# Attention chunks' chains moved between engines and steps, and the last chunk's division and output product put in front of slot 0

**Trace summary.** How to read it: one execution, slowest core, us unless ns; L and a number is a source line. 1 busy time by engine, 2 the same in 40 slices (tenths; PEclk the granted TensorE clock), 3 DMA queues, 4 the chain that set the end, 5 groups by cost and what they waited for, 6 DMA issues and landing times.

```text
span 633.1 us, 11781 instructions
## 1 busy us (share of the span) xinstructions
PE 513.0 (81%) x3865; PEld 289.6 (46%) x3865; DVE 418.6 (66%) x998; ACT 323.2 (51%) x563; POOL 258.3 (41%) x284
## 2 busy tenths in 40 slices
PE   2999966799999999987756787888889427759991
PEld 2533333577776555543312323322422126758990
DVE  6898937889999745586872986967124005755664
ACT  0878976569998001100451554447576316635660
POOL 3000004034445403132455885798123733375552
PEclk9999985899999899986886889978989859887996
DMA  8999953000100420117962211000302334448764
GB/s 316 406 421 422 377 171 124 18 19 18 34 17 1 97 49 0 38 37 159 86 131 70 70 46 25 1 1 1 80 24 78 127 101 147 133 132 259 212 198 148
DMA packets 52917, 75.92 MB, mean 120 GB/s; under 512 B 12512, under 2 KB 46352, under 8 KB 48512
## 3 DMA queue, kind: packets, MB, share of 16 engines
q1 hardware_dynamic: 49136, 70.34, 36.6%
q0 software_dynamic: 2272, 4.69, 2.1%
q10 hardware_dynamic: 1456, 0.22, 0.2%
HBM read 61.72 MB, written 11.12 MB: 115 GB/s over the span
## 4 chain that ended last, share of the span: by engine, by line
PE 45%; DVE 16%; issue 6%; ACT 5%; DMA 4%; POOL 4%; SPq 1%; POOLq 0%; DVEq 0%; ACTq 0%
PE ps L1451 8%; DVE A L2278 6%; PE ps L1379 6%; PE ps L1362 5%; PE ps L1729 5%; PE ps L1628 4%; PE ps L1620 3%; POOL slots_in L951 3%; PE ps L1528 3%; PE ps L1752 3%; PE ps L1476 2%; ACT A L1184 1%; DMA A<-R 1%; DMA slots_in<-R,A 1%; PE ps L1618 1%
## 5 line engine op out<-in xcount | busy, mean ns | idle before, releaser
L2278 DVE TENSOR_REDUCE A<-ps 128x1 f32<-128x512 f32 (+3 forms) x160 | 86.4, 601 | 20.0 <-PE ps L1528 19.3
L911 POOL TENSOR_TENSOR G<-G,A 128x1024 f32<-128x1024 f32 (+3 forms) x40 | 74.1, 1877 | 31.1 <-ACT A L1184 31.0
L1184 ACT ACTIVATE A<-ps 128x1024 f32<-128x1024 f32 (+3 forms) x80 | 67.2, 889 | 33.7 <-PE ps L1620 33.5
L1451 PE MATMUL ps<-A,G 128*128 128x512 f32 x128 | 60.9, 608 | 0.0
L1285 PE MATMUL ps<-R,G 128*128 128x512 f32 x128 | 59.2, 605 | 0.9 <-DVE G L1830 0.8
L1528 PE MATMUL ps<-A 96*128 96x512 f16 (+3 forms) x160 | 53.2, 394 | 7.1 <-DVE A L2278 4.8
L1379 PE MATMUL ps<-R 128*128 128x128 f16 x768 | 49.6, 223 | 6.4 <-DVE x L1950 4.2
L1379 PEld LDWEIGHTS ps<-R 128*128 128x128 f16 x768 | 46.6, 100 | 14.0 <-issue 5.0
L1047 ACT ACTIVATE R<-ps,b 128x512 f32<-128x512 f32 x64 | 43.9, 686 | 16.5 <-PE ps L1362 14.2
L1620 PE MATMUL ps<-A 97*128 97x512 f16 (+3 forms) x160 | 45.0, 381 | 8.0 <-ACT A L1184 8.0
L1729 PE MATMUL ps<-A 128*128 128x128 f16 (+1 forms) x702 | 50.4, 231 | 0.0
(11 more groups left out here) (291 smaller groups left out, 945.0 us busy)
## 6 DMA issues: line engine op xcount, KB each, us to landing
A<-in_adj_t SPq DMA_DIRECT2D x16, 1024.0 KB, 14.0
A<-w_split SPq DMA_DIRECT2D x39, 341.0 KB, 3.9
R<-in_adj_in SPq DMA_DIRECT2D x7, 1024.0 KB, 8.6
xn<-in_adj_in SPq DMA_DIRECT2D x5, 1024.0 KB, 12.9
xT<-in_adj_in SPq DMA_DIRECT2D x4, 1024.0 KB, 12.6
A<-in_f_w SPq DMA_DIRECT2D x16, 170.5 KB
w_split<-A SPq DMA_DIRECT2D x8, 341.0 KB, 4.7
slots_in<-R SPq DMA_DIRECT2D x1, 2496.0 KB, 18.5
```

The source lines that it names most:

```text
L911: pool.tensor_tensor(total, total, probabilities(n, pair)[:, :, t0:CW], ALU.add).then_inc(s_sum, 1)
L1184: act.activation(probabilities(n, pair)[:, :, t0:CW], ps[:, 2 * pair:2 * pair + 2, t0:CW], ACT.Exp, scale=1.0 / (SQ * SQ * float(HD) ** 0. ...
L1451: last = pe.matmul(ps[:, c % 2, :], G[:, j, :], A[:, j, CW * c:CW * c + CW], start=(j == 0 and c > 0), stop=(j == NT - 1), skip_group_chec ...
L2278: dve.reduce_max(pm[:, h, t % TPC, b:b + 1], ps[:, bank, 0:width], AX_X).then_inc(s_rmf, 1)
```

**Starting point.**

- median of 3 runs (lowest to highest): 638.47 us (637.99 to 639.18)
- the profiled execution's own time: 634.87 us
- its span: 633.1 us
- TensorE products, busy: 513.0 us, 81%
- VectorE, busy: 418.6 us, 66%
- ScalarE, busy: 323.2 us, 51%
- GpSimd, busy: 258.3 us, 41%

**Computes.**

```python
x = x + _L0_gnn_ref(_layernorm(x, axis=-1), adj, adj, ...)
x = x + _L0_ffn_ref(_layernorm(x, axis=-1)[None], ...)[0]
x = x + _L1_gnn_ref(_layernorm(x, axis=-1), adj, L1_gnn_w)
x = x + _L1_ffn_ref(_layernorm(x, axis=-1)[None], ...)[0]
# _L1_ffn_ref, 4 heads of 32, 2 key heads, 8 experts of 341, 2 chosen:
h = _rmsnorm(x, ln1_w)
...
scores = jnp.where(causal[None, None], scores, jnp.float32(-1e+30))
att = jax.nn.softmax(scores, axis=-1)
y = jnp.einsum('bhts,bhsd->bhtd', att, v).transpose(0, 2, 1, 3).reshape(Bx, Tx, Cx)
x = x + y @ wo.T
flat = _rmsnorm(x, ln2_w).reshape(-1, Cx)
probs = jax.nn.softmax(flat @ router_w.T, axis=-1)
tp, ti = jax.lax.top_k(probs, TOPK)
...
for e in range(NE):
    hh = jax.nn.silu(flat @ w1[e].T) * (flat @ w3[e].T)
    out = out + weights[:, e:e + 1] * (hh @ w2[e].T)
return x + out.reshape(Bx, Tx, Cx)
```

**Change tried.** Chunk 0's chain stays in chunk 1's steps, but its mean squares are taken by VectorE from bn_stats (mean squared plus variance) in place of ScalarE's squares, and the scaled rows and the first float16 part of "tr" move from ScalarE to VectorE, for chunks 0 to 2. Chunk 1's chain moves from the beginning of chunk 2's steps to their end and into chunk 3's, beside chunk 2's chain. The last chunk's "dt", "db", "out", squares and scaled rows go from slots 0 to 3 in front of slot 0 on all three engines; its squares stay on ScalarE, its scaled rows go to VectorE. Its "tr" and "logit" go from slots 4 and 5 to 0 and 1, "rank" from slot 8 to 4, and its routing steps from slots 6 to 11 to slots 2 to 7. GpSimd's root for chunk 1 goes behind the sums of all chunks. GpSimd's order behind that is kept.

```diff
@@ -496,12 +496,12 @@
         behind = {(0, 0): [("elu", 3), ("t", 2)], (0, 1): [("stat", 3)], (0, 2): [("rows1", 3)], (0, 3): [("t", 3)]}
 
 
-        chain_units = {(1, 1): [("dt", 0)], (1, 2): [("db", 0)], (1, 3): [("out", 0)], (1, 4): [("sq", 0), ("ms", 0)],
+        chain_units = {(1, 1): [("dt", 0)], (1, 2): [("db", 0)], (1, 3): [("out", 0), ("stats", 0)],
                        (1, 6): [("rows", 0)], (1, 7): [("tr", 0), ("rows2", 0)],
-                       (2, 0): [("logit", 0)], (2, 1): [("dt", 1)], (2, 2): [("db", 1)], (2, 3): [("out", 1)],
-                       (2, 4): [("sq", 1), ("ms", 1)], (2, 6): [("rows", 1)], (2, 7): [("tr", 1)], (2, 8): [("rows2", 1), ("logit", 1)],
-                       (3, 0): [("dt", 2)], (3, 1): [("db", 2)], (3, 2): [("out", 2), ("sq", 2), ("ms", 2)], (3, 3): [("rows", 2)],
-                       (3, 4): [("tr", 2)], (3, 5): [("logit", 2), ("choose", 0), ("rows2", 2)], (3, 6): [("exp", 0)],
+                       (2, 0): [("logit", 0)], (2, 7): [("dt", 1)], (2, 8): [("db", 1)],
+                       (3, 0): [("dt", 2), ("out", 1), ("db", 2)], (3, 1): [("out", 2), ("stats", 1), ("stats", 2)],
+                       (3, 2): [("rows", 1), ("rows", 2)], (3, 4): [("tr", 1), ("tr", 2)],
+                       (3, 5): [("logit", 1), ("logit", 2), ("choose", 0), ("rows2", 1), ("rows2", 2)], (3, 6): [("exp", 0)],
                        (3, 7): [("rank", 0)]}
         units_at = {}
         unit_no = {}
@@ -567,8 +567,8 @@
         PREPARE_AT = {(0, 1): 0, (0, 2): 1, (0, 3): 2, (1, 2): 3, (1, 5): 4, (2, 4): 5, (2, 8): 6, (3, 4): 7}
         OUT_FIRST = 8
         LOW_AT = {(0, 1): 0, (0, 2): 1, (1, 0): 2, (1, 2): 3, (1, 5): 4}
-        STEPS_AT = {6: (0, 7), 7: (7, CHOSEN), 8: (CHOSEN, WEIGHED), 9: (WEIGHED, 31), 10: (31, POSITIONED[1]),
-                    11: (POSITIONED[1], ROUTE_STEPS[1])}
+        STEPS_AT = {2: (0, 5), 3: (5, CHOSEN), 4: (CHOSEN, WEIGHED), 5: (WEIGHED, 31), 6: (31, POSITIONED[1]),
+                    7: (POSITIONED[1], ROUTE_STEPS[1])}
 
         block = ctx.enter_context(nc.Block())
 
@@ -938,8 +938,8 @@
                     rows_root(NC - 1)
                 if turn and (c, turn) in LOW_AT:
                     low_weights(LOW_AT[(c, turn)])
-                if (c, turn) in ((1, 5), (2, 5)):
-                    router_root(c - 1)
+                if (c, turn) == (1, 5):
+                    router_root(0)
                 if (c, turn) == (1, 2):
                     pool.wait_ge(s_hn, NC)
                     pool.wait_ge(s_kr, NC)
@@ -962,6 +962,7 @@
 
             low_weights(5)
             low_weights(6)
+            router_root(1)
             router_root(2)
             for c in range(NC - 1):
                 residual(c)
@@ -1133,18 +1134,18 @@
                 act.wait_ge(s_rm, unit_no[("tr", c)] + 1)
                 act.activation(th[:, CW * c:CW * c + CW], ps[:, unit_bank[("tr", c)], :], ACT.Copy, scale=SX).then_inc(s_thi, 1)
 
-            def router_rows(c, which):
-
-                if which == 0:
-                    act.wait_ge(s_r2, c + 1)
-                if (c, which) == (0, 0):
+            def second_router_rows(c):
+
+                act.wait_ge(s_r2, c + 1)
+                if c == 0:
                     act.wait_ge(s_kr, NC)
                 for t in range(TPC * c, TPC * c + TPC):
-                    last = act.activation(row_of(which, t)[:, 0:D], xn[:, t, :], ACT.Copy, scale=rd[:, t:t + 1])
-                last.then_inc(s_fn2 if which else s_fn, 1)
-
-            def row_squares(c):
-
+                    last = act.activation(second_rows[:, t, 0:D], xn[:, t, :], ACT.Copy, scale=rd[:, t:t + 1])
+                last.then_inc(s_fn2, 1)
+
+            def row_squares():
+
+                c = NC - 1
                 act.wait_ge(s_rmf, unit_no[("out", c)] + 1)
                 for q in range(TPC):
                     t = TPC * c + q
@@ -1184,24 +1185,18 @@
                     act.activation(probabilities(n, pair)[:, :, t0:CW], ps[:, 2 * pair:2 * pair + 2, t0:CW], ACT.Exp,
                                    scale=1.0 / (SQ * SQ * float(HD) ** 0.5)).then_inc(s_p, 1)
                 for what in units_at[(c, j)]:
-                    if what[0] == "tr":
-                        high_of_rows(what[1])
                     if what[0] == "t":
                         act.wait_ge(s_rm, unit_no[what] + 1)
                         act.activation(th[:, CW * what[1]:CW * what[1] + CW], ps[:, unit_bank[what], :], ACT.Copy,
                                        scale=SX).then_inc(s_thi, 1)
-                    if what[0] == "rows":
-                        router_rows(what[1], 0)
                     if what[0] == "rows2":
-                        router_rows(what[1], 1)
+                        second_router_rows(what[1])
                     if what[0] == "elu":
                         elu_exp(what[1])
                     if what[0] == "qsum":
                         high_queries(what[1])
                     if what[0] == "ksum":
                         high_keys(what[1])
-                    if what[0] == "sq":
-                        row_squares(what[1])
                     if what[0] == "exp":
                         router_exp(0, TILES[0])
                 turn = n - 2 * c * (c + 1)
@@ -1233,17 +1228,14 @@
                 act.wait_ge(s_y1, n + 1)
                 act.activation(slot_out(n), ps[:, Y_BANK + n % 2, 0:P], ACT.Copy, scale=slot_rows(n)[:, D:D + 1]).then_inc(s_yc, 1)
 
+            row_squares()
             slot_high(0)
             for k in range(SLOTS):
+                if k == 1:
+                    high_of_rows(NC - 1)
                 if k + 1 < SLOTS:
                     slot_high(k + 1)
-                if k == 2:
-                    row_squares(NC - 1)
                 if k == 3:
-                    router_rows(NC - 1, 0)
-                if k == 5:
-                    high_of_rows(NC - 1)
-                if k == 7:
                     router_exp(1, TILES[1])
                 if k >= 3:
                     copy_output(k - 3)
@@ -1755,23 +1747,19 @@
                         i += 1
                 last.then_inc(s_y1, 1)
 
+            for what in ("dt", "db", "out"):
+                unit((what, NC - 1))
             slot_transpose(0)
             for k in range(SLOTS + 2):
                 if k + 1 < SLOTS:
                     slot_transpose(k + 1)
-                if k == 0:
-                    unit(("dt", NC - 1))
                 if k < SLOTS:
                     hidden1(k)
                 if k == 0:
-                    unit(("db", NC - 1))
+                    unit(("tr", NC - 1))
                 if k == 1:
-                    unit(("out", NC - 1))
+                    unit(("logit", NC - 1))
                 if k == 4:
-                    unit(("tr", NC - 1))
-                if k == 5:
-                    unit(("logit", NC - 1))
-                if k == 8:
                     unit(("rank", 1))
                 if k >= 2:
                     output1(k - 2)
@@ -2299,11 +2287,16 @@
                 elif what[0] == "db":
                     c = what[1]
                     dve.tensor_tensor(yT[:, c, :], ps[:, bank, :], o_sb[c], ALU.mult).then_inc(s_rmf, 1)
-                elif what[0] == "ms":
-                    mean_square(what[1])
+                elif what[0] == "stats":
+                    row_statistics(what[1])
+                elif what[0] == "rows":
+                    router_rows(what[1])
                 elif what[0] == "tr":
                     c = what[1]
-                    dve.wait_ge(s_thi, NC + c + 1)
+                    if c < NC - 1:
+                        chain(dve.tensor_scalar(th[:, CW * c:CW * c + CW], ps[:, bank, :], SX, None, ALU.mult))
+                    else:
+                        dve.wait_ge(s_thi, NC + 1)
                     dve.scalar_tensor_tensor(out=tl[:, CW * c:CW * c + CW], in0=ps[:, bank, :], scalar=SX,
                                              in1=th[:, CW * c:CW * c + CW], op0=ALU.mult, op1=ALU.subtract).then_inc(s_rmf, 1)
                 elif what[0] == "w":
@@ -2356,10 +2349,30 @@
                     for step in range(CHOSEN, ROUTE_STEPS[0]):
                         route(step, TILES[0], 0)
 
+            def router_rows(c):
+
+                dve.wait_ge(s_r2, c + 1)
+                for t in range(TPC * c, TPC * c + TPC):
+                    last = dve.tensor_scalar(first_rows[:, t, 0:D], xn[:, t, :], rd[:, t:t + 1], None, ALU.mult)
+                last.then_inc(s_fn, 1)
+
+            def row_statistics(c):
+
+                w = slice(TPC * c, TPC * c + TPC)
+                for t in range(TPC * c, TPC * c + TPC):
+                    last = dve.bn_stats(bst[:, t, :], xn[:, t, :])
+                chain(last)
+                for t in range(TPC * c, TPC * c + TPC):
+                    last = dve.bn_aggr(mv[:, t, :], bst[:, t, :])
+                chain(last)
```

(22 more changed lines are left out.)

**Forecast.** The prediction took the tail to decide: slot 17 waits for the last chunk's rows, then slots run at TensorE's pace. Sum: 638.5 - 7.5 (tail) - 3 (attention) = 628.0 us, range 621 to 635.

**Outcome.** The edit cost 0.93% of the run time.

The changed kernel is slower: 642.39 us (median of 10, 640.61 to 646.58) against 635.99 us for the kernel before (median of 10 on the same chips), a ratio of 1.0093 with a 95% interval of 1.0063 to 1.0122. The profiled execution took 642.25 us, its span 640.4 us, 7.3 us more than the span before.

What follows compares the result with a forecast made beforehand.

Steps and rivals of the forecast that it cites:

- the attention term: In attention: VectorE takes over squares ScalarE delayed, chunk 1's chain runs beside chunk 2's; scatters 3 us net earlier.
- The term behind attention: In the tail: last chunk's work moves before slot 0, routing starts in slot 2; 6 to 9 us, say 7.5, saved.
- The gate: In the tail: the eighth output, sent first by GpSimd, holds back the last chunk's scatter until about 549 us.
- The named way to the other side: Doubled chain holds back first routing, statistics delay maxima: scatter 5 us later, tail returns only 3, 640.5 us; slower: 0.07.

**Why the prediction was wrong.**

It forecast 628.0 us, 10.5 faster; the kernel became 6.4 us slower. The main cause is one VectorE copy that stood for 17.04 us beside busy GpSimd, and TensorE with it.

- **The step that failed was the attention term, "3 us net earlier scatters".** It priced chunk 1's moved chain by usual durations ("a little VectorE and TensorE work"). One instruction of it, the copy of 512 columns from SBUF to SBUF, took 17.04 us in place of about 1, because GpSimd worked through nine further instructions (five additions, four halves of weight splits) without a pause. The first scatter came 13.55 us later instead of 3 us earlier. With chunk 1's copy and the product behind it alone put back to their early place the kernel took 622.17 us, 16.9 under the kernel before, and the stretch from the clearing of chunk 2's sums to the first scatter took 80.70 us in place of 99.10. With a reciprocal from PSUM in the copy's place, and nothing moved, it took 84.87 us there and 633.03 us in all. With GpSimd's work shortened by one weight split, and its three residual additions moved out of the way of chunk 2's rows, the copy ended with GpSimd, at 14.79 us, and the kernel was level with the one before. So the cause is shown from both sides.
- **The side effect was in the profile before.** There the copy of chunk 1 took 1.14 us, from 398.17 to 399.31 us, and chunk 2's, with GpSimd idle, 0.43 us:

```profile
398.17 1.14 DVE L2297 COPY A<-sm 128x512 f32<-128x512 f32 x1
...
448.48 0.43 DVE L2297 COPY A<-sm 128x512 f32<-128x512 f32 x1
```

GpSimd paused from 399.02 to 399.49 us:

```profile
391.63 7.39 POOL L911 TENSOR_TENSOR G<-G,A 128x256 f32<-128x256 f32 x6
399.49 9.29 POOL L911 TENSOR_TENSOR G<-G,A 128x1024 f32<-128x1024 f32 x4 [0.47 <-ACT A L1184]
```

A spread of 427 to 1136 ns over four equal copies was the hint that its length depends on another engine.

- **The moves in attention closed GpSimd's pauses.** In the kernel before, GpSimd waited for exponentials several times in chunk 2, for 3.72 us at 412 us and for 1.07 and 0.64 us between 427 and 434 us; with the part behind attention alone changed it still did. In the changed kernel its additions and weight splits, from 399.58 to 443.80 us, show no pause, and the copy had no gap to run in. With the copy early, the stretch from the clearing of chunk 2's sums to the first scatter was 12.8 us shorter than before. So the gain there is larger than the 3 us forecast, and the stop hid it. Whether it comes from ScalarE's lighter list or from chunk 1's chain leaving these steps was not separated.
- **Chunk 0's statistics cost time as well, which the sum put at nothing.** They end in two operations on 4 columns that read two tensors from SBUF; beside GpSimd's additions these took 1.85 and 2.26 us, where the same ones of chunks 1 and 2 took 0.16 each. The maxima of the next chunk waited behind them, TensorE stood for 5.4 us, and chunk 1's steps took 63.30 us in place of 57.22. They were 4.5 to 6.1 us longer in each of the three kernels with these statistics and the copy (9.9 with the reciprocal in the copy's place), and 0.1 longer with the part behind attention alone. No run took the statistics out, so that they are the cause is read from the trace and not shown.
- **Chunk 2's scaled rows, a smaller collision,** took 5.17 us for 0.88, as three residual additions and a split ran. This was taken away together with the shorter split, and both together were worth 0.8% of the time.
- **The term behind attention was right in kind and a little too big, and its size was partly luck.** It was sized at 7.5 us, 6 to 9. Alone on the kernel before it was worth 6.4 us by the ratio (2.2 to 10.6), 5.0 us between slots 0 and 17. The gate was the one foreseen: the eighth output was sent at 564.02 us, and the last chunk's scatter began right behind it at 565.65 us. Six slots with routing took 3.65 us each, as they did before (3.5). But that scatter began 34.3 us after slot 0, where the forecast had 31.4, and from it to slot 17 it was 13.5 us, where the forecast took 16; the two errors nearly cancel. (The 44.4 us given for the last 22 slots are 44.8 between the rows named, 571.08 and 615.92 us; nothing rests on it.)
- **The named way to the other side was half right.** It feared that the doubled chain holds back the routing and that the statistics delay the maxima, 5 us together. The doubled chain stayed in the run with the early copy, and that was the fastest of all. The maxima were delayed, but by chunk 0's statistics, one chunk earlier. The stop that cost most was not in it.

The blocking agrees with the Trainium skill, page "SBUF — State Buffer", section "Who interferes with whom": VectorE shares a pair of SBUF ports with GpSimd, copies and tensor-scalar operations that use both ports wait for it, and so does an operation with two SBUF inputs against a GpSimd one that reads. The copies, the scaled rows and the last two operations of the statistics above are of those kinds, and the reciprocal from PSUM, which did not wait, is not. The page says that whoever is first keeps the pair for the whole instruction; here the copy stood through the ends of nine GpSimd instructions, so the measurement goes further than the page.

**What to carry to other kernels.**

VectorE's copies, scaled rows and small two-input operations between SBUF tiles had no fixed price here while GpSimd worked (0.43 to 17.04 us for the same copy): before one is moved, look at what GpSimd does at the new moment and whether it pauses there, and at the spread of its durations in the profile before. Moving work can close the pauses of another engine, on which a third relied. A move on one engine's list and its undoing are cheap to run apart: here the part behind attention was worth about -6 us, the rest by difference about +13, and one place in a table decided the sign.

**What the runs showed of the hardware.**

- Chunk 1's copy on VectorE was held not for one GpSimd instruction but until GpSimd fell idle: it ended 0.28 us after GpSimd's last in the changed kernel, and 0.29 us with a split fewer.
- It is not always so. Chunk 2's four scaled rows got in one by one, about 1.3 us each, beside GpSimd's residual additions of about 1.25 us, so these did hand over between instructions. Nor is it the additions of probabilities as such: chunk 0's two operations on 4 columns each ended with one such addition (at 372.22 and 374.51 us, the additions at 372.20 and 374.50), and chunk 0's copy took 1.05 us and got in between two GpSimd instructions without a pause that the profile shows: it ended at 355.99 us, 0.29 us behind the addition's end, and a weight split followed that addition at once. What decides whether the turn passes is open; it was not tried.
- Not every operation between SBUF tiles waited: four aggregations of statistics took 0.38 us beside an addition of GpSimd, and 0.38 us with GpSimd idle.
- A reciprocal of 128x512 from PSUM took 3.35 us on VectorE, with GpSimd busy or idle, where other VectorE operations on 512 columns from PSUM took 0.69 us.
